# GRU and mixture of experts on one core: weights of all eight experts kept in SBUF and picked by a register, and an f16 input projection

### What is the reference?

```python
# x (16, 256, 512): 16 sequences, 256 steps, 512 features. 8 experts of 352 hidden units.
def cell(h, x):                      # a GRU, one step after the other
    gi = x @ W_ih + b_ih             # (16, 1536)
    gh = h @ W_hh + b_hh
    i_r, i_z, i_n = split(gi, 3); h_r, h_z, h_n = split(gh, 3)
    r = sigmoid(i_r + h_r); z = sigmoid(i_z + h_z)
    n = tanh(i_n + r * h_n)
    return (1 - z) * n + z * h
hs = scan(cell, cond_2048, x over time)

scores = hs @ Wg.T                   # top 2 of 8 experts for each of 4096 tokens
w = softmax(top 2 of scores), spread over the experts
for e in range(8):
    y += w[e] * ((silu(hs @ W1[e].T) * (hs @ W2[e].T)) @ W3[e].T)
return x + y
```

### What does the change do?

The two f16 parts of all eight experts stay in SBUF in one tile of [128, 8, 8704] f16; TensorE loads the tile's expert number in a register and takes its moving operand at an address worked out from it. The stores to DRAM and the loads per tile are gone; a small table of scales is fetched per tile in their place. To make room, the projection is done in f16 (scaled, split in high and low, three products as before), in blocks of four steps with moving tiles of 64 tokens, two batches of 72 matmuls in the third and fourth step of each block; x is scaled and split in units of 128 tokens; and the buffers of gathered rows, turned rows and results are single until the steps end. Gates are taken out of PSUM by DVE instead of ACT. The magnitude of an expert's weights is a maximum taken by DVE (tensor_reduce) instead of a sum taken by ACT. The raw f32 weights of an expert lie in the still empty slots of later experts, three experts are loaded ahead of the steps, and the copy of x to the output is spread over four steps.

```diff
+    MAG_AT = (0, 4, 8, 13, 17, 23, 27, 37)
+    RAW_SLOT = (7, 6, 5, 6, 7, 6, 7, 7)
+    RAW_AFTER = {3: 1, 4: 0, 5: 3, 6: 4, 7: 6}
+    ORDER = ((0, 1, 2),) * 7 + ((1, 0, 2),)
+    SPLIT_STEP = (1,) * 7 + (2,)
+    OUT_AT = (10, 18, 29, 38)
...
+    def batch_at(t):
+        i, s = divmod(t, BS)
+        return [("G", 2 * (i + 1) + s - 2)] if s >= 2 and i + 1 < BLOCKS else []
...
-        x_raw = sb("x_raw", [P, K, TOK])
-        x_split = sb("x_split", [P, 2, K, TOK], F32R)
-        wih = sb("wih", [P, WI, 2, MW * K * P], F32R)
-        gi = sb("gi", [P, 2, M, TOK])
-        whh_raw = gi[:, 1].rearrange("p a b -> p (a b)").rearrange("p (k m) -> p k m", k=K)
-
-        wbuf = sb("wbuf", [P, 2, WCOLS], F16)
-        RAWCOLS = RAW3 + HB * D
-        work = sb("work", [P, RAWCOLS])
-        raws = (work[:, :], wbuf[:, 1, 0:2 * RAWCOLS].bitcast(F32))
...
+        wexp = sb("wexp", [P, E, WCOLS], F16)
+        wih = sb("wih", [P, WI, 2, MW * K * P], F16)
+        x_raw = sb("x_raw", [P, K, P])
+        xs = sb("xs", [P, 2, K, P], F16)
+        gi = sb("gi", [P, 2, M, BTOK])
+        xgt = sb("xgt", [P, 4 * D], F16)
...
+        def weights(e, w, i):
+
+            at, size = ((UP1, UP2 // 2), (UP2, UP2 // 2), (UP3, HB * D))[w]
+            return wexp[:, bass.ds(e, 1), at + i * size:at + (i + 1) * size]
...
-            def store_weights(e, w):
-                sp.wait_ge(prep_lo, 3 * e + w + 1)
-                lo, hi = ((UP1, UP2), (UP2, UPW), (UPW, WCOLS))[w]
-                sp.dma_start(wscr[e][:, lo:hi], wbuf[:, 0, lo:hi]).then_inc(prep_stored[w], 16)
...
+            def load_raw(e):
+                if e in RAW_AFTER:
+                    sp.wait_ge(prep_lo, 3 * (RAW_AFTER[e] + 1))
+                for w in range(3):
+                    load_units(e, w)
...
-            def load_up(j, v):
-                if j < 2:
-                    for w in range(3):
-                        sp.wait_ge(prep_stored[w], 16 * (E + 1))
-                else:
-                    sp.wait_ge(ffn_ops, ffn(j - 2, "DOWN_SCALE"))
-                sp.dma_start(wbuf[:, j % 2, 0:UPW],
-                             wscr[bass.ds(v >> 5, 1), :, 0:UPW].rearrange("o p n -> (o p) n")
-                             ).then_inc(up_loaded[j % 2], 16)
-
-            def load_dn(j, v):
-                if j >= 2:
-                    sp.wait_ge(d_mm, j - 1)
-                sp.dma_start(wbuf[:, j % 2, UPW:WCOLS],
-                             wscr[bass.ds(v >> 5, 1), :, UPW:WCOLS].rearrange("o p n -> (o p) n")
-                             ).then_inc(dn_loaded[j % 2], 16)
+            def load_scales(j, v):
+                if j >= 4:
+                    sp.wait_ge(ffn_ops, ffn(j - 4, "DOWN_SCALE"))
+                elif j == 0:
+                    sp.wait_ge(prep_scale, E)
+                sp.dma_start(tsc[:, j % 4], etab[:, bass.ds((v >> 5) & 7, 1), :].rearrange("p o n -> p (o n)")
+                             ).then_inc(tsc_loaded[j % 4], 16)
+
+            def take_up(j):
+                v = tile_of(j)
+                load_meta(j, v)
+                load_scales(j, v)
...
+            load_x(0)
...
+            for k in range(K):
+                sp.dma_start(whh_raw[:, k], w_hh[:, k]).then_inc(whh_loaded[k], 16)
             for p in range(WI):
                 sp.dma_start(wi_raw(p), w_inproj[p]).then_inc(wi_loaded[p], 16)
-            for k in range(K):
-                sp.dma_start(whh_raw[:, k], w_hh[:, k]).then_inc(whh_loaded[k], 16)
-            sp.dma_start(x_raw[:, :, HALF:TOK], x_feat[0][:, :, HALF:TOK]).then_inc(xb_loaded, 16)
-            load_raw(0)
-            load_raw(1)
+            sp.wait_ge(wi_loaded[WI - 1], 16)
             load_x(1)
+            sp.wait_ge(consts, 2)
+            for e in range(3):
+                load_raw(e)
...
+                for e, before in RAW_AFTER.items():
+                    if t == MAG_AT[before] + 8:
+                        load_raw(e)
+                if t in OUT_AT:
+                    n = NTOK // len(OUT_AT)
+                    i = OUT_AT.index(t)
+                    sp.dma_start(out[i * n:(i + 1) * n], x_tok[i * n:(i + 1) * n]).then_inc(out_ready, 16)
+                if t % GS == 6 and t // GS + 2 < UNITS_X:
+                    load_x(t // GS + 2)
...
-                e, s = divmod(t, PREP_STEP)
-                if e < E and s < 3:
-                    act.wait_ge(raw_loaded[e % 2], RAW_DMAS[e])
-                    lo, hi = RAW_PARTS[s]
-                    if e:
-                        act.wait_ge(prep_max, e)
-                    S.activation(junk[:, 0:hi - lo], raws[e % 2][:, lo:hi], ACT.Abs,
-                                 accum_out=prep_sum[:, s:s + 1]).then_inc(prep_mag, 1)
-                e, s = divmod(t - 4, PREP_STEP)
-                if 0 <= e < E and s < 3:
-                    lo, hi = RAW_PARTS[s]
-                    act.wait_ge(prep_scale, e + 1)
-                    if e:
-                        act.wait_ge(prep_stored[s], 16 * e)
-                    S.activation(split_out(s, 0), raw_in(e, s), ACT.Copy, scale=prep_sc[:, s:s + 1]
-                                 ).then_inc(prep_hi, 1)
+                for e in range(E):
+                    s = t - MAG_AT[e]
+                    i, off = divmod(s - 4, SPLIT_STEP[e])
+                    if 0 <= i < 3 and off == 0:
+                        w = ORDER[e][i]
+                        act.wait_ge(prep_scale, e + 1)
+                        if i == 0:
+                            if e == 0:
+                                act.wait_ge(setup, N_SETUP)
+                            if e == 2:
+                                act.wait_ge(wi_lo, WI)
+                            if e == 4:
+                                act.wait_ge(meta_filled, 16)
+                            act.wait_ge(prep_lo, 3 * e)
+                        if e == E - 1:
+                            act.wait_ge(prep_lo, 3 * e + i)
+                        S.activation(split_out(e, w, 0), raw_in(e, w), ACT.Copy, scale=prep_sc[:, w:w + 1]
+                                     ).then_inc(prep_hi, 1)
 
...
+            def take_batch(n):
+                i, q = divmod(n, 2)
+                dve.wait_ge(gi_mm, n + 1)
+                for a in range(2):
+                    p = 2 * q + a
+                    m = MW * p
+                    V.scalar_tensor_tensor(
+                        out=gi[:, i % 2, m:m + MW],
+                        in0=BATCH_BANKS[q][:, a * MW * BTOK:(a + 1) * MW * BTOK].rearrange("p (m t) -> p m t", t=BTOK),
+                        scalar=gi_inv[:, i // 2 % 2, p:p + 1],
+                        in1=gi_bias[:, m:m + MW].unsqueeze(2).to_broadcast([P, MW, BTOK]),
...
+                for e in range(E):
+                    s = t - MAG_AT[e]
+                    if 0 <= s < 3:
+                        dve.wait_ge(raw_loaded[e], RAW_DMAS[e])
+                        V.tensor_reduce(prep_sum[:, s:s + 1], raw_in(e, s), AX_X, ALU.max,
+                                        apply_absolute_value=True).then_inc(prep_mag, 1)
+                    if s == 3:
+                        dve.wait_ge(prep_max, e + 1)
+                        if e:
+                            dve.wait_ge(prep_hi, 3 * e)
+                        powers(prep_pw[:], prep_sc[:], prep_max_sb[:])
+                        chain(V.tensor_scalar(etab[:, e, 0:2], prep_pw[:, 0:2], 2.0 ** -14, scale(SC_IH),
+                                              ALU.mult, ALU.mult))
+                        V.tensor_scalar(etab[:, e, 2:4], prep_pw[:, 2:3].to_broadcast([P, 2]), 2.0 ** -28, None,
+                                        ALU.mult).then_inc(prep_scale, 1)
+                    i, off = divmod(s - 5, SPLIT_STEP[e])
+                    if 0 <= i < 3 and off == 0:
+                        w = ORDER[e][i]
+                        dve.wait_ge(prep_hi, 3 * e + i + 1)
+                        V.scalar_tensor_tensor(out=split_out(e, w, 1), in0=raw_in(e, w), scalar=prep_sc[:, w:w + 1],
+                                               in1=split_out(e, w, 0), op0=ALU.mult, op1=ALU.subtract
+                                               ).then_inc(prep_lo, 1)
 
...
-            def project(n, half):
-                p = pieces[n]
-                if half == 0:
-                    pe.wait_ge(x_lo, p.chunk + 2 if p.chunk else 1 + (p.lo > 0))
-                    if n < HEAD:
-                        pe.wait_ge(wi_lo, p.m // MW + 1)
-                    taken, tiles_b = BEFORE_PIECE[n] if n >= HEAD else (max(0, n - 1), 0)
-                    if taken:
-                        pe.wait_ge(gi_taken, taken)
-                    if p.bank and tiles_b:
-                        pe.wait_ge(ffn_ops, ffn(tiles_b - 1, "HID"))
-                dst = PIECE_BANKS[p.bank][:, 0:p.hi - p.lo]
-                row, j = divmod(p.m, MW)
-                todo = [(i, k) for i in range(3) for k in range(K)]
-                size = len(todo) // p.halves
```

(148 more changed lines are left out.)

358 lines of the change are left out of this document (169 added, 189 removed).

### What does the profiler show before the change?

The page is one execution under the profiler, slowest core; times in us unless marked ns, Lnnn a source line. Parts: engine busy times, 40 slices in busy tenths (PEclk is TensorE's granted clock), DMA queues, the critical chain, the costliest instruction groups (busy, mean ns, idle before and its releaser), DMA issues.

```text
span 1633.6 us, 70030 instructions
## 1 busy us (share of the span) xinstructions
PE 1432.9 (88%) x29788; PEld 1167.9 (71%) x29788; DVE 923.8 (57%) x3653; ACT 926.1 (57%) x2332; POOL 407.2 (25%) x857
## 2 busy tenths in 40 slices
PE   5688766799999999999999999999999988766676
PEld 4677655788888878887888888888887777533343
DVE  4477565666666666666666666666666666412221
ACT  4486664555656666666666656666565555423333
POOL 1002121032222222222222222222222222422222
PEclk9788877699999999999999999999999999878988
DMA  9747454444444444445444544444444444477764
GB/s 288 240 152 215 128 152 143 180 163 143 148 145 141 144 150 143 144 145 170 145 145 145 170 145 145 145 135 142 143 142 122 151 160 142 140 224 240 244 210 139
DMA packets 93735, 265.73 MB, mean 163 GB/s; under 512 B 33007, under 2 KB 50415, under 8 KB 83312
## 3 DMA queue, kind: packets, MB, share of 16 engines
q1 hardware_dynamic: 75472, 227.60, 42.3%
q0 software_dynamic: 17952, 33.64, 9.1%
HBM read 217.47 MB, written 55.79 MB: 167 GB/s over the span
## 4 chain that ended last, share of the span: by engine, by line
PE 69%; DVE 8%; ACT 7%; DMA 7%; issue 7%; POOL 2%; SPq 1%; DVEq 0%; POOLq 0%; ACTq 0%
PE gn_bank L1092 10%; PE gz_ps L1092 10%; PE b_ps L1113 9%; PE y_ps L1176 7%; PE b_ps L1139 7%; PE a_ps L1139 6%; PE gi_ps L1113 5%; PE gr_ps L1077 5%; PE gr_ps L1083 5%; DMA work<-h_tok,mt 3%; DMA mt<-meta 2%; PE tr_ps L1153 1%; PE tr_ps L1163 1%; ACT junk L664 1%; ACT wbuf L672 1%
## 5 line engine op out<-in xcount | busy, mean ns | idle before, releaser
L1092 PE MATMUL gn_bank<-hlog,whh 128*128 128x32 f16 x8192 | 247.2, 177 | 13.5 <-issue 13.3
L1092 PE MATMUL gz_ps<-hlog,whh 128*128 128x32 f16 x8192 | 246.6, 177 | 2.7 <-issue 2.5
L539 POOL DMA_INDIRECT out_y<-work,mt x71 | 114.7, 1616 | 497.4 <-ACT work L745 337.5
L1092 PEld LDWEIGHTS gn_bank<-hlog,whh 128*128 128x128 f16 x8192 | 225.3, 96 | 14.7 <-issue 14.6
L1092 PEld LDWEIGHTS gz_ps<-hlog,whh 128*128 128x128 f16 x8192 | 225.1, 96 | 3.4 <-issue 3.2
L1077 PEld LDWEIGHTS gr_ps<-hlog,whh 128*128 128x128 f16 x4096 | 126.7, 97 | 138.0 <-DVE hlog L908 71.9
L1077 PE MATMUL gr_ps<-hlog,whh 128*128 128x16 f16 x4096 | 142.8, 170 | 85.8 <-DVE hlog L908 61.9
L690 ACT ACTIVATE rs<-rpre,sc 128x64 f32<-128x64 f32 x256 | 88.7, 346 | 199.3 <-DVE rpre L882 198.1
L1113 PE MATMUL b_ps<-x_split,wih 128*128 128x512 f32 (+1 forms) x792 | 198.6, 396 | 0.0
L882 DVE TENSOR_REDUCE rpre<-gr_ps 128x64 f32<-128x128 f32 x256 | 74.0, 289 | 186.8 <-PE gr_ps L1083 184.6
L1176 PE MATMUL y_ps<-wbuf,work 128*128 128x512 f16 x639 | 171.2, 403 | 1.8 <-ACT work L722 1.8
(11 more groups left out here) (169 smaller groups left out, 2331.2 us busy)
## 6 DMA issues: line engine op xcount, KB each, us to landing
wbuf<-wscr SPq DMA_DIRECT2D x71, 1410.0 KB, 7.0
wbuf<-wscr SPq DMA_DIRECT2D x71, 768.0 KB
h_tok<-xrow SPq DMA_DIRECT2D x32, 256.0 KB, 2.6
x_raw<-in_x_feat SPq DMA_DIRECT2D x7, 1024.0 KB, 4.9
wscr<-wbuf SPq DMA_DIRECT2D x9, 768.0 KB, 4.5
wscr<-wbuf SPq DMA_DIRECT2D x9, 706.0 KB, 3.3
wscr<-wbuf SPq DMA_DIRECT2D x9, 704.0 KB, 3.8
work<-in_w_units SPq DMA_DIRECT2D x8, 512.0 KB
```

Source lines behind the costliest of these rows:

```text
L539: pool.indirect_dma_start(out=out, out_offset=bass.IndirectOffsetOnAxis(ap=mt[:, j % RING, 0:1].bitcast(I32), axis=0), in_=ysc[:, j % 2], ...
L1092: mm = pe.matmul(dst[:, j], whh[:, i, k, m * P:(m + 1) * P], h[:, k], start=False, stop=True, skip_group_check=True)
```

### What were the times without the change?

| | before |
|---|---|
| median of 3 runs | 1655.08 us (1649.62 to 1657.72) |
| the profiled execution | 1635.34 us, its span 1633.6 us |
| busy PE | 1432.9 us (88%), 29788 matmuls |
| busy PE weight loads | 1167.9 us (71%) |
| busy DVE, ACT, POOL | 923.8, 926.1, 407.2 us |
| DMA | 265.73 MB, mean 163 GB/s |

### What was expected?

Expert preparation was taken to limit the first 48 steps, TensorE the middle, and weight traffic slowing small transfers the end. Terms -65 - 35 + 28 + 10 = -62 us gave 1595 us, range 1545 to 1650.

### What happened to the run time?

The kernel needs nearly the same time, 0.47% less.

The change took the kernel from a median of 1649.88 us to 1643.78 us (10 runs each), a ratio of 0.9953 with an interval of 0.9931 to 0.9974: about 0.5% faster, where 1595 us was predicted.

| | before | after |
|---|---|---|
| median of 10 runs | 1649.88 us | 1643.78 us |
| span of the profiled execution | 1633.6 us | 1635.0 us |
| PE busy | 1432.9 us | 1413.5 us (86%), 37708 matmuls |
| DVE, ACT, POOL busy | 923.8, 926.1, 407.2 us | 1079.3, 861.2, 439.7 us |
| DMA | 265.73 MB | 88.61 MB, mean 54 GB/s |

The account below looks back on a forecast made before the run.

Parts of the forecast that it names:

- The projection a step: Middle steps: 36 f16 matmuls of 64 columns cost 0.9 to 1.05 us a step, no cheaper than the old projection's 1.0.
- Reading the number: Middle steps: reading the expert number, broken bursts and more DVE work between steps together add an estimated 10 us.
- The last 32 steps: Last 32 steps, which had no projection before: it now runs on to step 252, about +28 us.
- The first 48 steps: First 48 steps, held up by expert preparation: fall from about 6 us to 5.2 us a step, about -35 us.
- The start: Stretch until step 0: the prediction's sum had no term for it, so 0 us.
- The end: After the steps: without weight traffic a tile falls from about 11.5 to 7 to 8 us; 19 tiles return about 65.
- The rival named in the prediction: Projection matmuls: register addresses or 64 columns issue at 40 ns, not 28; +110 us, about 1700 us; slower given 0.09.

### Why was the prediction wrong?

**The main cause.** The change did give the kernel's end what was hoped, 80 us, and some 64 to 82 us were lost elsewhere (the low figure against the slower of two traces of the kernel before). The main cause is TensorE reading each tile's expert number into a register and working out addresses from it: with the expert fixed at build time and all else as in the change, the kernel took 1603.65 us, a ratio of 0.9737 to the kernel before instead of 0.9953. The second is DVE (VectorE) as the engine that takes the experts' magnitudes: with ACT's (ScalarE's) sums put back alone the kernel took 1624.10 us, a ratio of 0.9842. Against the forecast of -62 us the stages missed by +10 (the start), +48 (the first 48 steps), +35 (the steps 48 to 223), -14.5 (the last 32 steps) and -15 us (the end). The steps that failed most are thus the -35 us for the first 48 steps and the 10 us for the middle.

**The projection a step: right.** It was said that 36 f16 matmuls of 64 columns would cost as much as 4.5 float32r ones of 512 columns, about 1.0 us a step. In the window of 640 to 1000 us they were busy 1.14 and 1.17 us a step. A burst of 72 took 2.26 us, so one follows the other by (2.26 - 0.193)/71 = 29 ns, the upper one of the 25 and 29 ns of the estimate. The page "TensorE: Matmul & The Clock Gate" of the Trainium skill (section "Back-to-back issue gap") has a floor of about 25 ns from 1 to 64 columns; the trace agrees at 32 columns, 25 ns, and is 4 ns above at 64.

**Reading the number: mis-sized, the worst term of the middle.** The prediction gave 10 us to reading the number, broken bursts and more DVE work together. The read, with the address operations that hang on it, costs 37.7 us between the steps 48 and 255: with the expert fixed at build time a step fell from 5.47 to 5.29 us, where the kernel before has 5.23 (5.29 in another execution), so the other two parts of the term cost nothing that shows. From the last matmul ahead of the turning of the gathered rows to the first one of it are 588 ns on average, and 27 ns with the expert fixed. The gap is thus about 0.56 us a tile (0.14 us a step, four steps a tile), in a stage with TensorE busy 99% of the time before; the other 0.04 us a step lie elsewhere in TensorE's queue, and no run tells what in it. The page "DMA: Bandwidth & Descriptors" of the Trainium skill (section "Latency and other measured facts") has a floor of about 600 ns for a tensor_load; this load from SBUF took 297 ns at the least, so here the measurement decides.

**The last 32 steps: right in sign, half the size.** A projection of 1.0 us a step that wasn't there before was to cost 28 us. These steps grew by 13.5 us, and with that projection left out again they fell by only 8.4 us (one execution), after which TensorE waited for the hidden state; 4.5 of the 13.5 us are the read of the expert number, which the forecast had in another term. The step that failed was to take the last steps as full of TensorE's work like the ones before: without the projection the chain of a step through DVE and ACT sets 5.0 to 5.1 us.

**The first 48 steps: wrong in sign.** They were to fall to 5.2 us each, 35 us less, because stores were gone and the sums had left ACT. They rose from 281.0 to 293.9 us. Two readings failed in it. The first is that of what held the kernel before: sums, stores and loads that wait on each other. Between 60 and 340 us DVE waited 24.8 us there for GpSimd's maximum over partitions (prep_max_sb), in two steps of 19.1 and 13.3 us; the 48 steps are 31 us over 48 times 5.2 us in all. The wait of before and of after:

```profile
DVE prep_max_sb L844 <- POOL prep_max_sb L612: 24.8, 2, 15.4
```

```profile
DVE prep_max_sb L890 <- POOL prep_max_sb L618: 10.8, 2, 9.4
```

Ahead of that maximum GpSimd does its share of the routing, and then starts nothing for 5.9 and 6.5 us, in the kernel after for 5.8 us; the trace shows no one it waits for, and why it stands stays open. The change shortened DVE's wait and didn't remove it: the longest step is still 16.8 us, and with ACT's sums put back, and still no stores, the 48 steps took 282.5 us, as before.

The second reading looked at what ACT is rid of and not at what DVE gets: DVE now takes the gates from PSUM, and its maximum costs as much as ACT's sum. A piece of DVE's order in a step where all meet:

```profile
152.73 0.74 DVE L881 SCALAR_TENSOR_TENSOR gi<-b_ps,gi_inv,gi_bias 128x192 f32<-128x192 f32 x2 [1.43 <-PE b_ps L1166]
153.38 1.81 DVE L915 SCALAR_TENSOR_TENSOR wexp<-wexp,prep_sc 128x1536 f16<-128x1536 f32 x1
155.11 1.75 DVE L900 TENSOR_REDUCE prep_sum<-wexp 128x1 f32<-128x1536 f32 x1
156.77 0.28 DVE L932 TENSOR_REDUCE rpre<-gr_ps 128x64 f32<-128x128 f32 x1
```

DVE waits 1.43 us for the batch of the projection, takes it, splits, takes the maximum, and only then begins the next step's reduction, for which TensorE had been ready for some 3 us; this step took 8.3 us. The page "VectorE: DVE Perf Modes" of the Trainium skill (section "The perf-mode tier table") lists tensor_reduce with the slowest mode alone; the trace agrees, 1.75 us for 1536 columns, 1.14 ns a column. From 60 to 340 us DVE was busy 217 us and ACT 127, where before it was 171 and 174. Moved back to ACT, the magnitudes gave 11.4 us, and cut to 8 columns 10.7 us. The order of DVE's work gave 5.4 us when the gates were taken last. TensorE was busy 182 of these 280 us instead of 212, and the granted clock fell with it, from 0.80 to 0.69 of 2.4 GHz, with more of the stretch at the 1.2 GHz level; a batch of 72 matmuls, 2.26 us at full clock, took 3.85 us in one place there. What else keeps these steps from 5.2 us each, and what DVE's taking of the gates costs by itself, no run shows.

**The start: left out of the sum.** Step 0 began 10.1 us later. W_hh is now loaded ahead of the projection's weights, which need a maximum over partitions, a scale and a split; TensorE's first matmul waited 43.0 us for the split weights, before it was 13.4 us. That this order and these scales are the cause is read from the program and these waits; no run tests it.

**The end: right, and larger.** The forecast of -65 us rested on the expert weights crowding the small transfers. In the kernel before with nothing but the last tiles' weight fetches left out, the tail fell from 232.8 to 172.6 us, and the gather from about 6.0 us to between 3.4 and 4.7 us. The change gave 80.3 us; about 20 of them are not the traffic, and no run isolates them. The sum had no term for the clock. From step 255 to the end, in the kernel before, in it without the last weights, and in the kernel after (length, busy PE, PEld, DVE, ACT, POOL, clock, DMA share, GB/s):

```profile
1400.80:1633.60 232.80, 153.89 (x955) 88.07 (x951) 51.93 (x158) 80.03 (x142) 62.02 (x76) 0.83 0.66 205
```

```profile
1418.90:1591.50 172.60, 130.60 (x955) 78.79 (x951) 52.01 (x158) 79.35 (x142) 61.88 (x76) 0.93 0.27 44
```

```profile
1482.50:1635.00 152.50, 128.42 (x953) 80.00 (x949) 51.95 (x158) 78.39 (x142) 62.19 (x76) 0.95 0.29 47
```

The same matmuls keep TensorE busy 153.9 us at a mean granted clock of 0.83 and 128.4 us at 0.95. So 25 of the 80 us are TensorE's own work done quicker, and 55 are idle time that is gone.

**The rival named in the prediction**, matmuls with a register address or with 64 columns issued slower, say 40 ns for 28, did not come about: 29 ns for the projection, and 149 ns for 352 columns at a register address as at a fixed one. What costs most is the reading of the number, not its use as an address.

### What carries over to other kernels?

Removing traffic from a stage bound by compute gave nothing there, and the instruction that chooses the data may cost more than the traffic did: here a read of one number on the full engine's own queue was a gap of 0.56 us each time, so count tiles times gaps in the stage that has no slack. Before work is moved from one engine to another, add up the busy time of both in that very stage, with all that the same change gives the receiver. A term per step is only worth its duration where the step is bound by that engine; look for the chain that lies just beneath.

### What did the runs show of the hardware?

A load of one number from SBUF took 318 ns in TensorE's queue in the kernel after and 275 ns in SyncE's in the kernel before (medians of 71 each). Register operations of 46 ns between matmuls of 352 columns left their spacing at 149 ns. Metadata loads of 1 KB and gathers of 128 rows took 5.2 and 6.1 us with the core's DMA at 212 GB/s, and 3.5 and 3.4 to 4.7 us at 48 GB/s; the kernel after has two gathers of 5.5 and 4.3 us on its chain at 47 GB/s, so not every one is quick without traffic. Between its routing work and a maximum over partitions that DVE already waited for, GpSimd started nothing for 6.5 and 5.9 us in the kernel before and for 5.8 us in the kernel after.
